# A fused four-layer kernel on one core: another order of steps in the engines' tables

## The chip, the core and the metric

The kernel runs on one core of a Trainium2 chip. A core has five engines, each with its own stream of instructions: TensorE (PE in the rows, with its weight loads as PEld) multiplies matrices, VectorE (DVE) and ScalarE (ACT) work element by element, GpSimd (POOL) does slow elementwise work and issues scattered transfers, and SyncE (SP) issues transfers. They wait for one another by semaphores only. The metric is the device time of one execution in microseconds (us), lower being better.

## The reference

Sixteen sequences of 512 tokens with 128 channels go through four layers, each followed by a residual sum and a layer norm:

```
x = layernorm(x + rwkv6_attention(x))      # low-rank mixes, decayed linear attention, 2 heads of 64
x = layernorm(x + prototype_moe(x))        # 8 small experts of 32, top 2, all computed
x = layernorm(x + min_gru(x))              # gated recurrence along the tokens
x = layernorm(x + capacity_moe(x))         # 8 experts of 512, top 2, at most 2048 tokens each
```

The attention layer forms five mixed inputs per token (w, k, v, r, g), products of them with five weight matrices, and a linear attention whose state decays per channel. The second and fourth layers choose two of eight experts by a score. The fourth layer's rank of a token within its expert counts over all tokens before it, so its tokens are scattered into slots by expert first, and its experts run after that.

## The kernel before, in words

The work has three stages. In the first, all sixteen sequences ("rows", j = 0 to 15) go through the first three layers and the routing of the fourth, and each row's tokens are scattered to their experts' slots. Then come 32 expert tiles of 512 tokens, and last the sum of each token's two parts with the final layer norm. The change touches the first stage alone.

The first stage is a software pipeline of 20 turns (i = 0 to 19). Its stages are MIX (mixed inputs and their products), WKV (linear attention and first norm), FFN (second layer), GRU (third layer, routing, scatter) and PICK (the top-2 choice for the second and the fourth layer at once). Each is cut into numbered steps, and each engine has a table of entries (stage, step, lag): in turn i the engine does that step for row i - lag, in the order of the table. The first five turns and the last four are written out, and turns 5 to 15 are a loop on each engine. There is no barrier between turns, so an entry at the end of a table with lag 0 and one at the start with lag 1 stand at the same place. The order is a table of numbers. An engine takes its instructions strictly in that order and stops at the first whose semaphores are not there, whatever stands behind it.

What one turn does around the change, by its lines:

- TensorE: r's product (L728, needs the fourth mixed input and `exp_w` read out of the same bank), v's product (L732), the ranks of routed tokens (L885 to L888, needs `chosen` from VectorE), the transposed expert weights (L842), gate's product (L737), the expert weights spread over channels (L848, needs `expert_wt` copied by ScalarE), the attention's first level (L757 with `recep_u`), the second layer's output (L852 to L855, needs `hid` from VectorE), six more levels of attention (L757), state products (L801), the second layer's input products (L838, twice), w's and k's products (L722, L724).
- VectorE: for each level a masked copy (L1136) and three multiplies (L1124 to L1126), the mixes (L1096), the second layer's output `x2` (L1237), the router's scores (L1194 to L1209), the top-2 choice (L1309 to L1321).
- GpSimd: powers of -0.5 and 0.5 (L1334: `gn_rstd`, `ln1_rstd`, `ln2_rstd`, `ln3_rstd`, the long `rc` and `rc_rstd`), the five additions that finish the mixed inputs (L1340), the addition of destinations (L1369, L1371) and eight scattered transfers per row (L1383).
- ScalarE: all activations (helper line L898), in the order `tanh_h`, `half_h`, `td_hid`, `exp_w`, `decay`, squares `wkv_sq`, `key`, `lead`, `recep` and so on.

The chain of the router is `rc` (GpSimd), `rc_sum` (VectorE), `rc_rstd` (GpSimd), `rc_norm`, `scores`, the choice, `chosen` (VectorE), then L885 on TensorE.

Of the kernel before, what the change touches and what calls it, by code (L numbers as in the profile page):

```python
# [59 lines left out]
def build_network(nc, x_t, params, masks, experts, out):  # L60
    with ExitStack() as ctx:
# [493 lines left out]
        def last_act(act):  # L555
# [23 lines left out]
        MIX, WKV, FFN, GRU, PICK = range(5)  # L579
# [3 lines left out]
        PE_ORDER = (  # L583
            (WKV, 0, 1), (FFN, 11, 3), (WKV, 18, 2), (WKV, 1, 1), (MIX, 2, 0), (FFN, 12, 3), (WKV, 2, 1),
            (MIX, 3, 0), (WKV, 20, 2), (WKV, 3, 1), (FFN, 13, 3), (MIX, 4, 0), (GRU, 0, 3), (GRU, 1, 3),
            (WKV, 21, 2), (WKV, 4, 1), (MIX, 5, 0), (WKV, 5, 1), (FFN, 0, 2), (FFN, 1, 2), (MIX, 6, 0),
            (WKV, 6, 1), (GRU, 4, 3), (FFN, 3, 2), (MIX, 7, 0), (WKV, 7, 1), (MIX, 8, 0), (WKV, 8, 1),
            (WKV, 9, 1), (GRU, 6, 3), (FFN, 5, 2), (WKV, 10, 1), (MIX, 9, 0), (MIX, 11, 0), (MIX, 13, 0),
            (GRU, 9, 3), (FFN, 9, 2), (FFN, 10, 2), (MIX, 16, 0),
        )  # L590
        ACT_ORDER = (
            (FFN, 11, 3), (WKV, 19, 2), (MIX, 2, 0), (WKV, 20, 2), (GRU, 0, 3), (GRU, 1, 3), (WKV, 21, 2),
            (FFN, 0, 2), (FFN, 1, 2), (GRU, 4, 3), (WKV, 7, 1), (FFN, 4, 2), (WKV, 8, 1), (GRU, 6, 3),
            (FFN, 6, 2), (MIX, 8, 0), (MIX, 10, 0), (WKV, 12, 1), (MIX, 12, 0), (PICK, 1, 3), (MIX, 13, 0),
            (MIX, 14, 0), (FFN, 9, 2), (MIX, 16, 0),
        )
        DVE_ORDER = (
            (MIX, 0, 0), (WKV, 0, 1), (MIX, 1, 0), (WKV, 18, 2), (WKV, 1, 1), (GRU, 12, 4), (FFN, 12, 3),
            (WKV, 19, 2), (WKV, 2, 1), (MIX, 3, 0), (MIX, 20, 1), (WKV, 3, 1), (FFN, 13, 3), (MIX, 4, 0),
            (WKV, 21, 2), (WKV, 4, 1), (GRU, 1, 3), (MIX, 5, 0), (GRU, 2, 3), (WKV, 5, 1), (GRU, 3, 3),  # L600
            (FFN, 1, 2), (MIX, 6, 0), (WKV, 6, 1), (GRU, 5, 3), (FFN, 2, 2), (MIX, 7, 0), (WKV, 7, 1),
            (WKV, 9, 1), (FFN, 4, 2), (GRU, 7, 3), (FFN, 6, 2), (PICK, 0, 3), (FFN, 8, 2), (GRU, 11, 3),
            (WKV, 13, 1), (FFN, 10, 2), (FFN, 11, 2),
        )
        POOL_ORDER = (
            (WKV, 21, 2), (MIX, 4, 0), (GRU, 16, 4), (GRU, 5, 3), (FFN, 2, 2), (MIX, 5, 0), (FFN, 5, 2),
            (GRU, 10, 3), (MIX, 6, 0), (MIX, 7, 0), (MIX, 8, 0), (WKV, 13, 1), (FFN, 12, 2),
        )

        FILL = 5  # L610
# [873 lines left out]
```

## Time and profile before

| | us |
|---|---|
| median of 3 runs | 1275.88 (1270.29 to 1279.22) |
| profiled execution, its own time | 1281.75 |
| its span | 1280.0 |
| first stage, until the last scatter's issue | about 989 |
| turns of the loop, from one L885 to the next | 53.3 to 56.1 |

The span is 1.75 us shorter than the profiled execution's own time. Over the span TensorE is busy 76%, VectorE 61%, GpSimd 47% and ScalarE 44%. These are averages over three unlike stages, so the first stage is read from its own turns. In a timeline row the bracket tells how long the engine had been idle before the instruction, and what it waited for.

### The profile page before, as it was taken

How to read it: one execution, taken by the hardware profiler on the slowest of the kernel's cores; microseconds unless marked ns; L12 is line 12 of the kernel's file. 1: busy time of each engine (PE TensorE's matmuls, PEld its weight loads, DVE VectorE, ACT ScalarE, POOL GpSimd, SP SyncE). 2: the span in 40 equal slices, each digit the busy share in tenths (PEclk: the TensorE clock that was granted, in tenths of full speed). 3: DMA queues.
4: the chain of work that ended last, by engine and by line, in shares of the span. 5: the costliest groups of instructions: out<-in, count | busy, mean ns of one | idle time of the engine just before them, and what ended most of it. 6: DMA issues, size and time to landing. Idle time of an engine off the chain costs nothing. (4 is left out here: it accounts for less than half of the span.)

```text
span 1280.0 us, 23375 instructions
## 1 busy us (share of the span) xinstructions
PE 969.7 (76%) x7952; PEld 625.0 (49%) x7952; DVE 783.6 (61%) x2141; ACT 563.0 (44%) x1436; POOL 607.2 (47%) x500
## 2 busy tenths in 40 slices
PE   4666988878798787988879888786651899999700
PEld 1333545445455444555545454454421688888600
DVE  4535657676666766667676676745222677777556
ACT  0233344343443434344342443523411688888525
POOL 1114146273553726447263562724524166666676
PEclk8989979898898988989898898976755899999955
DMA  9920001100010100101101010010000233333165
GB/s 198 172 51 9 26 10 43 34 26 35 14 41 9 49 31 19 41 8 41 33 25 36 13 41 25 23 49 8 10 5 16 57 86 106 90 99 98 52 219 183
DMA packets 48466, 68.20 MB, mean 53 GB/s; under 512 B 6390, under 2 KB 31296, under 8 KB 48288
## 3 DMA queue, kind: packets, MB, share of 16 engines
q1 hardware_dynamic: 31776, 48.40, 15.5%
q0 software_dynamic: 8192, 14.97, 3.6%
q10 hardware_dynamic: 8448, 4.20, 1.1%
q8 instruction: 27, 0.44, 0.1%
q14 instruction: 23, 0.19, 0.1%
HBM read 31.49 MB, written 38.01 MB: 54 GB/s over the span
## 5 line engine op out<-in xcount | busy, mean ns | idle before, releaser
L1334 POOL TENSOR_TENSOR ln_rstd<-ln_var,powers 128x4 f32<-128x4 f32 x48 | 55.2, 1149 | 310.4 <-DVE ln_var L1233 196.1
L482 POOL DMA_INDIRECT parts<-tile_out,tile_dest x128 | 137.4, 1073 | 95.4 <-issue 64.5
L1136 DVE COPY_PREDICATED att<-mask,wkv_banks 128x512 f32<-128x512 uint32 x112 | 81.2, 725 | 136.2 <-PE wkv_banks L757 135.8
L1383 POOL DMA_INDIRECT slots_in<-x_rows,slot_scatter x128 | 137.4, 1073 | 51.1 <-issue 51.1
L436 DVE TENSOR_TENSOR act_low<-act_h,act_high 128x512 fp32r<-128x512 f32 x128 | 85.4, 688 | 54.3 <-ACT act_high L386 54.3
L1340 POOL TENSOR_TENSOR mixed<-mixed,x_in 128x512 f32<-128x512 f32 x80 | 86.1, 1093 | 50.6 <-DVE mixed L1096 50.6
L1334 POOL TENSOR_TENSOR rc<-rc_sq,powers 128x32 f32<-128x32 f32 x16 | 87.7, 5483 | 11.1 <-DVE rc_sq L1190 11.1
L757 PE MATMUL wkv_banks<-recep,key 64*64 64x64 f32 x3072 | 68.7, 228 | 20.5 <-DVE key L1126 15.6
L757 PEld LDWEIGHTS wkv_banks<-recep,key 64*64 64x64 f32 x3072 | 55.9, 138 | 56.2 <-issue 54.1
L1334 POOL TENSOR_TENSOR gn_rstd<-gn_var,powers 128x8 f32<-128x8 f32 x16 | 26.7, 1669 | 117.1 <-DVE gn_var L1163 117.1
L386 ACT CAST act_high<-act_h 128x512 fp32r<-128x512 f32 x128 | 76.0, 623 | 0.0
L715 PE MATMUL mix<-lora,lora_bz 128*128 128x512 f32 x128 | 70.0, 632 | 2.2 <-ACT lora L898 2.2
L1096 DVE SCALAR_TENSOR_TENSOR mixed<-mix,par,dx 128x512 f32<-128x512 f32 x80 | 59.8, 747 | 7.7 <-PE mix L715 7.4
L405 ACT ACTIVATE act_h<-wkv_banks,expert_par 128x512 f32<-128x512 f32 x64 | 43.1, 689 | 27.8 <-PE wkv_banks L368 27.8
L337 PE MATMUL tail<-act_high,w_high 128*128 128x512 f32 x128 | 53.0, 414 | 0.0
L339 PE MATMUL tail<-act_high,w_low 128*128 128x512 f32 x128 | 50.4, 394 | 0.0
L898 ACT ACTIVATE ffn_sq<-ffn,small 128x512 f32<-128x512 f32 x16 | 11.0, 689 | 88.7 <-PE ffn L855 88.7
L338 PE MATMUL tail<-act_low,w_high 128*128 128x512 f32 x128 | 50.0, 390 | 0.0
L1153 DVE COPY state<-wkv_banks 64x64 f32<-64x64 f32 x32 | 7.1, 222 | 64.8 <-PE wkv_banks L795 64.3
L728 PE MATMUL mix<-mixed,par 128*128 128x512 f32 x32 | 22.2, 781 | 31.2 <-POOL mixed L1340 31.2
L562 ACT ACTIVATE y_out<-y_rows,shift,last_rstd 128x128 f32<-128x128 f32 x64 | 26.3, 482 | 42.0 <-DVE shift L543 27.2
L405 ACT ACTIVATE act_h<-ffn,expert_par 128x512 f32<-128x512 f32 x64 | 44.7, 698 | 0.0
(270 smaller groups left out, 2661.3 us busy)
## 6 DMA issues: line engine op xcount, KB each, us to landing
slots_in<-empty_slot SPq DMA_DIRECT2D x8, 1040.0 KB, 22.1
tile_in<-slots_in SPq DMA_DIRECT2D x32, 260.0 KB, 2.7
parts<-no_output SPq DMA_DIRECT2D x16, 512.0 KB, 3.6
part_in<-parts SPq DMA_DIRECT2D x16, 512.0 KB, 4.6
expert_par<-experts SPq DMA_DIRECT2D x8, 514.5 KB, 4.5
x_in<-x_t SPq DMA_DIRECT2D x16, 256.0 KB, 2.6
x_res<-x_t SPq DMA_DIRECT2D x16, 256.0 KB, 2.8
out_dram<-y_out ACTq DMA_DIRECT2D x16, 256.0 KB, 2.8
```

The source lines that it names most:

```text
L337: mm(down_bank[:, :], w2_of(w_high, s, k), act_high[:, b, k, :], start=(k == 0), stop=False)
L386: nc.scalar.copy(act_high[:, b, m, :], act_h[:, b, m, :]).then_inc(sem["act_high_ready"], 1)
L405: nc.scalar.activation(act_h[:, b, m, :], up_banks[m][:, :], ACT.Gelu, bias=b1_of(s, m)).then_inc(sem["act_ready"], 1)
L436: v.tensor_tensor(act_low[:, b, m, :], act_h[:, b, m, :], act_high[:, b, m, :], ALU.subtract).then_inc(sem["act_split_ready"], 1)
L482: nc.gpsimd.indirect_dma_start(parts, bass.IndirectOffsetOnAxis(ap=tile_dest[:, u, r:r + 1], axis=0), tile_out[:, b, r, :], None, bounds_c ...
L715: mm(ps[:, :], lhs, rhs, start=True, stop=True).then_inc(sem["miu_ps"], 1)
L757: last = mm(by_head[q * 64:q * 64 + 64, h, c, :], key[h * 64:h * 64 + 64, tok], right[h * 64:h * 64 + 64, tok], start=True, stop=True)
L1096: stt(mixed[:, f, :], (mix0, mix1)[f % 2][:, :], p("lam", f, f + 1), dx[:, :], ALU.add, ALU.mult).then_inc(sem["mixed_part"], 1)
L1136: v.copy_predicated(att[:, :, :, :], mask[:, step, :].unsqueeze(1).unsqueeze(1).to_broadcast([P, HEADS, SUB, 64]), by_head).then_inc(sem[" ...
L1334: return g.tensor_tensor(out, in_, powers[:, which, 0:n], ALU.pow)
L1340: g.tensor_tensor(mixed[:, f, :], mixed[:, f, :], x_in[:, 1:T + 1], ALU.add).then_inc(sem["mixed_ready"], 1)
L1383: g.indirect_dma_start(slots_in, bass.IndirectOffsetOnAxis(ap=slot_scatter[:, n * SUB + c:n * SUB + c + 1], axis=0), x3_rows[:, n, c, :], ...
```

## The change

The four tables get another order of the same steps. No instruction, tile or wait is added or removed. On TensorE gate's product stands ahead of the spread expert weights, the state products ahead of the second input product of the second layer, and that layer's first products earlier among the attention's levels. On GpSimd the mixed inputs' additions are spread out and the additions of destinations move to the turn's start, one lag later. On ScalarE `x1`, `key_rows`, `td_hid`, the squares and `recep` move ahead of neighbours. On VectorE the second norm's variance goes behind an attention level, and the router's first sum behind a mix.

```diff
         PE_ORDER = (
...
-            (WKV, 21, 2), (WKV, 4, 1), (MIX, 5, 0), (WKV, 5, 1), (FFN, 0, 2), (FFN, 1, 2), (MIX, 6, 0),
+            (WKV, 21, 2), (WKV, 4, 1), (MIX, 5, 0), (FFN, 0, 2), (WKV, 5, 1), (MIX, 6, 0), (FFN, 1, 2),
...
-            (GRU, 9, 3), (FFN, 9, 2), (FFN, 10, 2), (MIX, 16, 0),
+            (GRU, 9, 3), (FFN, 9, 2), (MIX, 16, 0), (FFN, 10, 2),
         )
...
         POOL_ORDER = (
-            (WKV, 21, 2), (MIX, 4, 0), (GRU, 16, 4), (GRU, 5, 3), (FFN, 2, 2), (MIX, 5, 0), (FFN, 5, 2),
-            (GRU, 10, 3), (MIX, 6, 0), (MIX, 7, 0), (MIX, 8, 0), (WKV, 13, 1), (FFN, 12, 2),
+            (WKV, 13, 2), (GRU, 10, 4), (FFN, 12, 3), (MIX, 4, 0), (WKV, 21, 2), (GRU, 16, 4), (MIX, 5, 0),
+            (GRU, 5, 3), (FFN, 2, 2), (MIX, 6, 0), (FFN, 5, 2), (MIX, 7, 0), (MIX, 8, 0),
         )
```

On TensorE at the end of a turn (mix0 holds gate's product, ffn0 and ffn1 the spread weights):

```order
 L842 MATMUL ffn1<-par,expert_w3 24x128 x4
+L737 MATMUL mix0<-mixed,par 128x512
 L848 MATMUL ffn0<-expert_wt,exact 128x512
 L848 MATMUL ffn1<-expert_wt,exact 128x512
-L737 MATMUL mix0<-mixed,par 128x512
 L626 REGISTER_ALU
 L626 COMPARE_AND_BRANCH
```

Gate's product now stands between the transposed expert weights and the product that waits for their copy.

On GpSimd, one turn from the first norm's power on, before:

```order
L1334 TENSOR_TENSOR ln1_rstd<-ln1_var,powers 128x4
L1340 TENSOR_TENSOR mixed<-mixed,x_in 128x512
L1383 DMA slots_in<-x3_rows,slot_scatter 16384x130 x8
L1334 TENSOR_TENSOR ln3_rstd<-ln3_var,powers 128x4
L1334 TENSOR_TENSOR rc<-rc_sq,powers 128x32
L1340 TENSOR_TENSOR mixed<-mixed,x_in 128x512
L1334 TENSOR_TENSOR rc_rstd<-rc_sum,powers 128x8
L1369 TENSOR_TENSOR x3_rows<-dest,no_output 128x8
L1371 TENSOR_TENSOR dest<-dest,dest_step 128x8
L1340 TENSOR_TENSOR mixed<-mixed,x_in 128x512 x3
```

And the same stretch now, beginning one power earlier:

```order
L1334 TENSOR_TENSOR ln2_rstd<-ln2_var,powers 128x4
L1340 TENSOR_TENSOR mixed<-mixed,x_in 128x512
L1334 TENSOR_TENSOR ln1_rstd<-ln1_var,powers 128x4
L1383 DMA slots_in<-x3_rows,slot_scatter 16384x130 x8
L1340 TENSOR_TENSOR mixed<-mixed,x_in 128x512
L1334 TENSOR_TENSOR ln3_rstd<-ln3_var,powers 128x4
L1334 TENSOR_TENSOR rc<-rc_sq,powers 128x32
L1340 TENSOR_TENSOR mixed<-mixed,x_in 128x512
L1334 TENSOR_TENSOR rc_rstd<-rc_sum,powers 128x8
L1340 TENSOR_TENSOR mixed<-mixed,x_in 128x512 x2
```

The first addition now stands ahead of `ln1_rstd`, the second ahead of `ln3_rstd`, the third ahead of `rc_rstd`, and two are left behind it.

On ScalarE before r's product on TensorE, before:

```order
L898 ACTIVATE tanh_h<-ffn,small 128x512
L898 ACTIVATE half_h<-ffn,small 128x512
L898 ACTIVATE td_hid<-mix 128x512
L898 ACTIVATE exp_w<-mix,par 128x512
L916 REGISTER_ALU
L898 ACTIVATE decay<-exp_w 128x512
L898 ACTIVATE wkv_sq,gn_ms<-tail 128x64 x8
L898 ACTIVATE key<-mix 128x512
```

And now:

```order
L898 ACTIVATE tanh_h<-ffn,small 128x512
L898 ACTIVATE half_h<-ffn,small 128x512
L898 ACTIVATE wkv_sq,gn_ms<-tail 128x64 x8
L898 ACTIVATE exp_w<-mix,par 128x512
L916 REGISTER_ALU
L898 ACTIVATE decay<-exp_w 128x512
L898 ACTIVATE key<-mix 128x512
L898 ACTIVATE recep<-mix 128x512
```

The squares now stand ahead of `exp_w`, which r's product on TensorE waits for, and `td_hid` has left this place.

## Rows read from the trace of the kernel before

**Rows 1.** Waits in ten turns: engine, tile, line, releaser: us, times, longest us.

```profile
PE mix L728 <- POOL mixed L1340: 24.1, 11, 2.2
...
PE gru L885 <- DVE chosen L1319: 19.5, 10, 2.6
```

**Rows 2.** Three loop turns, turn 16: length, five engines' busy time, PEclk, DMA share, GB/s.

```profile
449.42:503.92 54.50, 44.97 (x432) 27.09 (x432) 36.34 (x102) 22.38 (x68) 26.97 (x21) 0.91 0.09 29
503.92:560.02 56.10, 48.28 (x432) 28.67 (x432) 36.29 (x102) 22.33 (x68) 26.97 (x21) 0.85 0.09 28
560.02:613.30 53.28, 43.69 (x433) 26.23 (x433) 36.45 (x102) 22.48 (x68) 26.96 (x21) 0.94 0.10 30
831.66:888.06 56.40, 41.40 (x403) 27.25 (x403) 29.38 (x95) 18.02 (x60) 21.89 (x16) 0.71 0.10 32
```

**Rows 3.** Timeline of one turn, TensorE: start us, us, engine, line, tile, count.

```profile
503.92 0.41 PE L885 MATMUL gru<-chosen,par 128*128 128x32 f32 x2 [2.62 <-DVE chosen L1319]
...
507.59 1.19 PE L848 MATMUL ffn<-expert_wt,exact 24*128 24x512 f32 x2 [0.77 <-ACT expert_wt L898]
508.70 2.08 PE L737 MATMUL mix<-mixed,par 128*128 128x512 f32 x2
...
555.43 2.06 PE L728 MATMUL mix<-mixed,par 128*128 128x512 f32 x2 [2.19 <-POOL mixed L1340]
557.29 1.82 PE L732 MATMUL mix<-c_wv,mixed 128*128 128x128 f32 x8
```

**Rows 4.** The same turn on GpSimd.

```profile
529.16 1.01 POOL L1334 TENSOR_TENSOR ln_rstd<-ln_var,powers 128x4 f32<-128x4 f32 x1 [5.55 <-DVE ln_var L1174]
530.13 1.09 POOL L1340 TENSOR_TENSOR mixed<-mixed,x_in 128x512 f32<-128x512 f32 x1
...
543.36 5.47 POOL L1334 TENSOR_TENSOR rc<-rc_sq,powers 128x32 f32<-128x32 f32 x1
...
550.77 2.06 POOL L1334 TENSOR_TENSOR rc_rstd<-rc_sum,powers 128x8 f32<-128x8 f32 x1 [0.88 <-DVE rc_sum L1200]
...
553.25 3.18 POOL L1340 TENSOR_TENSOR mixed<-mixed,x_in 128x512 f32<-128x512 f32 x3
```

**Rows 5.** The same turn on VectorE.

```profile
530.20 0.69 DVE L1178 TENSOR_TENSOR x_rows<-tail,ln_rstd 128x512 f32<-128x512 f32 x1 [1.12 <-POOL ln_rstd L1334]
...
543.46 0.47 DVE L1126 TENSOR_TENSOR key<-key,total 128x256 f32<-128x256 f32 x1
...
552.86 0.23 DVE L1205 TENSOR_TENSOR rc_norm<-rc_cen,rc_rstd 128x64 f32<-128x64 f32 x1 [1.09 <-POOL rc_rstd L1334]
...
553.40 0.98 DVE L1207 TENSOR_TENSOR rc_norm<-rc_norm 128x32 f32<-128x32 f32 x1
554.42 1.01 DVE L1209 TENSOR_TENSOR scores<-rc_norm,router_shift 128x32 f32<-128x32 f32 x1
555.35 1.62 DVE L1225 SCALAR_TENSOR_TENSOR tanh_h<-tanh_h,half_h 128x512 f32<-128x512 f32 x1
556.90 0.21 DVE L1309 TENSOR_REDUCE best<-scores 128x8 f32<-128x64 f32 x1
```

**Rows 6.** VectorE in turn 16, where GpSimd has no mixed input to add.

```profile
883.40 0.23 DVE L1205 TENSOR_TENSOR rc_norm<-rc_cen,rc_rstd 128x64 f32<-128x64 f32 x1 [1.08 <-POOL rc_rstd L1334]
...
883.93 0.19 DVE L1207 TENSOR_TENSOR rc_norm<-rc_norm 128x32 f32<-128x32 f32 x1
...
884.87 0.21 DVE L1309 TENSOR_REDUCE best<-scores 128x8 f32<-128x64 f32 x1
```

**Rows 7.** ScalarE ahead of r's product in the turn of rows 3.

```profile
553.23 0.63 ACT L898 ACTIVATE decay<-exp_w 128x512 f32<-128x512 f32 x1
...
555.34 0.65 ACT L898 ACTIVATE key<-mix 128x512 f32<-128x512 f32 x1
```

**Rows 8.** TensorE in turns 16 and 17.

```profile
862.51 1.03 PE L757 MATMUL wkv_banks<-recep,key 64*64 64x64 f32 x32 [2.19 <-DVE key L1126]
...
894.23 2.08 PE L852 MATMUL ffn<-x,folded 128*128 128x512 f32 x2 [1.02 <-DVE hid L1230]
```

More of the change, by code:

```diff
@@ L585, in build_network @@
             (MIX, 3, 0), (WKV, 20, 2), (WKV, 3, 1), (FFN, 13, 3), (MIX, 4, 0), (GRU, 0, 3), (GRU, 1, 3),
-            (WKV, 21, 2), (WKV, 4, 1), (MIX, 5, 0), (WKV, 5, 1), (FFN, 0, 2), (FFN, 1, 2), (MIX, 6, 0),
+            (WKV, 21, 2), (WKV, 4, 1), (MIX, 5, 0), (FFN, 0, 2), (WKV, 5, 1), (MIX, 6, 0), (FFN, 1, 2),
             (WKV, 6, 1), (GRU, 4, 3), (FFN, 3, 2), (MIX, 7, 0), (WKV, 7, 1), (MIX, 8, 0), (WKV, 8, 1),
-            (WKV, 9, 1), (GRU, 6, 3), (FFN, 5, 2), (WKV, 10, 1), (MIX, 9, 0), (MIX, 11, 0), (MIX, 13, 0),
@@ L589, in build_network @@
-            (GRU, 9, 3), (FFN, 9, 2), (FFN, 10, 2), (MIX, 16, 0),
+            (WKV, 9, 1), (GRU, 6, 3), (WKV, 10, 1), (FFN, 5, 2), (MIX, 9, 0), (MIX, 11, 0), (MIX, 13, 0),
+            (GRU, 9, 3), (FFN, 9, 2), (MIX, 16, 0), (FFN, 10, 2),
         )
         ACT_ORDER = (
-            (FFN, 11, 3), (WKV, 19, 2), (MIX, 2, 0), (WKV, 20, 2), (GRU, 0, 3), (GRU, 1, 3), (WKV, 21, 2),
-            (FFN, 0, 2), (FFN, 1, 2), (GRU, 4, 3), (WKV, 7, 1), (FFN, 4, 2), (WKV, 8, 1), (GRU, 6, 3),
-            (FFN, 6, 2), (MIX, 8, 0), (MIX, 10, 0), (WKV, 12, 1), (MIX, 12, 0), (PICK, 1, 3), (MIX, 13, 0),
@@ L595, in build_network @@
-            (MIX, 14, 0), (FFN, 9, 2), (MIX, 16, 0),
+            (MIX, 16, 1), (FFN, 11, 3), (WKV, 19, 2), (MIX, 2, 0), (WKV, 20, 2), (GRU, 0, 3), (WKV, 21, 2),
+            (GRU, 1, 3), (FFN, 0, 2), (FFN, 1, 2), (GRU, 4, 3), (WKV, 7, 1), (WKV, 8, 1), (MIX, 8, 0),
+            (FFN, 4, 2), (GRU, 6, 3), (FFN, 6, 2), (WKV, 12, 1), (MIX, 10, 0), (MIX, 12, 0), (MIX, 13, 0),
+            (PICK, 1, 3), (MIX, 14, 0), (FFN, 9, 2),
         )
         DVE_ORDER = (
-            (MIX, 0, 0), (WKV, 0, 1), (MIX, 1, 0), (WKV, 18, 2), (WKV, 1, 1), (GRU, 12, 4), (FFN, 12, 3),
@@ L599, in build_network @@
-            (WKV, 19, 2), (WKV, 2, 1), (MIX, 3, 0), (MIX, 20, 1), (WKV, 3, 1), (FFN, 13, 3), (MIX, 4, 0),
+            (MIX, 0, 0), (WKV, 0, 1), (MIX, 1, 0), (WKV, 18, 2), (WKV, 1, 1), (WKV, 19, 2), (WKV, 2, 1),
+            (FFN, 12, 3), (GRU, 12, 4), (MIX, 3, 0), (MIX, 20, 1), (WKV, 3, 1), (FFN, 13, 3), (MIX, 4, 0),
             (WKV, 21, 2), (WKV, 4, 1), (GRU, 1, 3), (MIX, 5, 0), (GRU, 2, 3), (WKV, 5, 1), (GRU, 3, 3),
-            (FFN, 1, 2), (MIX, 6, 0), (WKV, 6, 1), (GRU, 5, 3), (FFN, 2, 2), (MIX, 7, 0), (WKV, 7, 1),
@@ L602, in build_network @@
-            (WKV, 9, 1), (FFN, 4, 2), (GRU, 7, 3), (FFN, 6, 2), (PICK, 0, 3), (FFN, 8, 2), (GRU, 11, 3),
-            (WKV, 13, 1), (FFN, 10, 2), (FFN, 11, 2),
+            (MIX, 6, 0), (FFN, 1, 2), (WKV, 6, 1), (GRU, 5, 3), (FFN, 2, 2), (MIX, 7, 0), (WKV, 7, 1),
+            (WKV, 9, 1), (FFN, 4, 2), (GRU, 7, 3), (FFN, 6, 2), (PICK, 0, 3), (WKV, 13, 1), (FFN, 8, 2),
+            (GRU, 11, 3), (FFN, 10, 2), (FFN, 11, 2),
         )
         POOL_ORDER = (
-            (WKV, 21, 2), (MIX, 4, 0), (GRU, 16, 4), (GRU, 5, 3), (FFN, 2, 2), (MIX, 5, 0), (FFN, 5, 2),
```

## The prediction, made before the changed kernel ran

> **What bounds the kernel now.** I read the list of waits first, then the loop's turns one by one, then the timelines of one turn on four engines. In ten turns TensorE waits twice per turn for something long: 2.19 us for the fourth mixed input ahead of r's product, and 1.95 us a turn (19.5 over 10) for `chosen` ahead of L885 [rows 1]. The rest of its waits in a loop turn are shorter than a microsecond. The second wait carries the turn, because everything that TensorE does up to the next `x2` is queued behind L885. The first does not: r's and v's products end before TensorE's wait of 2.62 us for `chosen` even begins [rows 3]. So the cycle to follow is this: `chosen`, TensorE's queue from L885 on, the attention levels and `x2`, `ln1_rstd` on GpSimd, scatter, `rc`, `rc_rstd`, then VectorE's scores and choice, and `chosen` again.
>
> GpSimd is the busy part of its second half: from `ln1_rstd` at 529.16 to the end of the last addition at 556.43 it has hardly a gap [rows 4]. VectorE's part between `rc_rstd` and the choice is stretched: L1207, L1209 and L1225 take 0.98, 1.01 and 1.62 us and end with, or just behind, the three additions that GpSimd runs from 553.25 on [rows 4, 5]. In turn 16, without additions, L1207 takes 0.19, and the way from L1205 to the choice takes 884.87 - 883.40 = 1.47 us instead of 556.90 - 552.86 = 4.04 [rows 5, 6]. So the collision of these adds with VectorE costs 2.57 us in each loop turn, on the cycle.
>
> The turns differ by TensorE's clock alone. Granted clocks of 0.94, 0.91 and 0.85 mean 6.4, 9.8 and 16.8 us at the lower of the two levels (1.2 of 2.4 GHz; twice the missing share times the turn), and the turns last 53.28, 54.50 and 56.10 us [rows 2]. That is (56.10 - 53.28) / (16.8 - 6.4) = 0.27 us per us at the low level, 11.0 us of it per turn on average. It fell after the two idle stretches around r's product, and came back while TensorE was busy.
>
> **The change, part by part.** Nothing is added or removed, so every term is a wait.
>
> *Gate's product ahead of the spread weights (TensorE).* Today L848 waits 0.77 us for the copy of the transposed weights, and gate's product (2.08 us at the low level) stands behind it [rows 3]. In the new order that product covers the copy: -0.77 us between L885 and the attention's first level. The cover it gave to VectorE's `hid` shrinks to that level's 32 products. With no cover at all, L852 waited 1.02 us in turn 17 [rows 8]. The level lasts about that long at the low clock, so I charge nothing, and 0.4 as the other end.
>
> *GpSimd's first addition, ahead of `ln1_rstd`.* It leaves the stretch between `ln1_rstd` and the scatter (1.09 us, at 530.13) and runs while VectorE works on an attention level, which `x2` is queued behind [rows 4]. There its collision is new. Today it lies beside L1178, which reads PSUM and takes its usual 0.69 us, so such an instruction is not held [rows 5]. The level's masked copy reads PSUM too, its three multiplies read SBUF twice like L1207. I charge the length of one addition less one such instruction, 1.09 - 0.69 = 0.40 us. The ends are 0 (all of it beside instructions that read PSUM) and 1.09. Up to `x2` that leaves -0.77 + 0.40 = -0.37 us.
>
> *Second addition ahead of `ln3_rstd`, third ahead of `rc_rstd`.* From `ln1_rstd` to the end of `rc`, one addition is taken out and one put in: 0. Between `rc` and `rc_rstd` GpSimd waits 0.88 us for `rc_sum` [rows 4], and the third addition takes the place that the second has now: 0, with 0.3 either way.
>
> *Two additions left behind `rc_rstd`, destinations gone.* VectorE is now held by two additions, 2 x 1.06 = 2.12 us (3.18 for three, [rows 4]), and then needs 884.87 - 883.93 = 0.94 us from L1207 to the choice [rows 6]: 3.06 instead of 4.04. I take -0.9. The ends are 0, should other collisions replace the lost one, and -2.57.
>
> *ScalarE's squares ahead of `exp_w`, r's product.* The squares take 555.34 - 553.23 - 0.63 = 1.48 us [rows 7]. `exp_w`, which was done by 553.23, ends near 554.7, so r's product starts only some 0.7 us earlier than today's 555.43 [rows 3]: the wait for GpSimd becomes one for ScalarE. Off the cycle, it costs nothing as long as v's product ends ahead of `chosen`. The margin is the 2.62 us for which TensorE waits there, less the 1.3 us by which `chosen` comes earlier, plus the 0.7: about 2 us.
>
> *First products of the second layer earlier, state products ahead of the second one (TensorE), and ScalarE's and VectorE's other swaps.* VectorE works without a gap through the attention's last levels, so the earlier products shorten nothing in a loop turn: 0. In turn 16, TensorE idles 2.19 us for VectorE's `key` ahead of a level [rows 8], where the second layer's first product now fits: -1.5 once, between 0 and -2.19. The second norm's variance, later by one level on VectorE, still leads to its power just in time for TensorE: 0.
>
> **The sum.** A turn loses 0.37 + 0.9 = 1.27 us. That holds in the turns with a row in MIX and one in GRU, i = 3 to 15, thirteen of them: 16.5 us, and with turn 16, 18 us. Against the profiled execution's 1281.75 this gives 1263.7. The median of the runs shown is 5.9 us below that execution, and from the median I get 1275.88 - 18 = **1258 us**. A measurement of this kernel can tell about 1% from no change (its runs spread over 0.7%), and 1% below is 1263.
>
> **A rule weighed.** VectorE's L1126 began 0.10 us after the 5.47 us power `rc` and took 0.47 us [rows 4, 5], so a power does not hold it, whereas an addition does. The Trainium skill ("SBUF — State Buffer", "Who interferes with whom") says that a VectorE instruction with two SBUF inputs contends with a GpSimd instruction that reads SBUF, and that whoever issues first keeps the shared port for the whole instruction. For the additions the trace agrees (L1207's 0.98 against 0.19); for the power, which reads SBUF as well, it does not. By that rule the power, which starts earlier relative to VectorE's last level now, would hold three multiplies for some 5 us each turn, and the time would be near 1323.
>
> **The rivals.**
>
> *The low clock lasts longer (slower).* The new order could leave TensorE's clock down for more of the stretch behind L885, where its queue is the cycle: gate's wide product is moved away from the narrow products that follow. Turn 16 has a granted clock of 0.71, low for 32.7 of 56.40 us [rows 2]. With low time doubled, 11 us more at 0.27 is +3.0 a turn, net +1.73, thirteen times, less 1.5: 1297 us. It decides from 1.27 / 0.27 = 4.7 us more of low time per turn. Against it: the idle stretches become no longer and 0.77 us of idle goes. Chance 0.11.
>
> *The low clock lasts shorter.* If each turn came out like the 53.28 us one, 1.35 us below the mean of the three [rows 2], it would be 2.62 a turn and 1240 us. For it: less idle. Against it: both long waits stay, slightly shorter. Chance 0.12.
>
> *The additions hold VectorE as much as before.* In their new places two or three of them meet the multiplies of the levels. With the upper end of the first (+0.32 up to `x2`) and nothing saved behind `rc_rstd`, the sum is +4 - 1.5: 1278 us. For it: VectorE is nearly full there. Chance 0.12.
>
> *r's product becomes late.* If the squares and what stands ahead of them on ScalarE push v's product past `chosen`, TensorE gives the 0.9 back, and 13 x 0.37 + 1.5 = 6 us are left: 1270 us. It decides from a delay of 2 us. Chance 0.09.
>
> *GpSimd's powers hold VectorE for their whole length.* 13 x 5 us on top of the forecast is 1323 us, against L1126's 0.47 us [rows 5]. Chance 0.02.
>
> **How the numbers follow.** The forecast keeps 0.54. By its own terms (0 to 1.09 for the first addition, part of the ends behind `rc_rstd`) it reaches from 1248 to 1268, and some seven tenths of it lie below 1263: 0.39. With the shorter clock, faster by over 1% has 0.5. Slower by over 1% (above 1289) is most of the longer clock, and the held powers: 0.1. The rest, 0.4, is within 1%. The range runs from 1239 to 1283: it takes in the forecast, the late product, the additions' case and most of the shorter clock.
>
> **What would show it.** In a loop turn of the changed kernel L737 should follow L842 with no wait, and L848 stand without one; the way from L1205 to L1309 should be near 3.1 us; the wait ahead of r's product should name ScalarE's `exp_w`; turns should last 52 to 55 us, three lengths by the clock as now. I am wrong on the first addition if `x2` comes no earlier after L885, and wrong on the whole if granted clocks per turn differ from 0.85 to 0.94.

## The result and the profile after

The changed kernel takes **1233.17 us** (median of four runs) against 1277.38 in the same comparison: a ratio of **0.9649**, 95% interval 0.9613 to 0.9685. One of the four took 1273.45 us at a granted clock of 0.853 (the others 1227.64 to 1235.08 us at 0.882 to 0.890); the ratio leaves it out, and no trace tells where its clock fell. The forecast was 1258, the range 1239 to 1283. The profiled execution took 1227.64 us, its span 1225.8 (before: 1280.0). The gain is more than twice the forecast.

Where it lies: from the first L885 to the end of turn 16, thirteen turns, the span is 49.7 us shorter. Ahead of them 6.3 us are gone; behind them 1.8 us more are spent. The sum is the 54.2 us between the two spans. Nine turns in the middle of the loop, before and then after (a row of the windows view: stretch, its length, busy time of TensorE, its weight load, VectorE, ScalarE, GpSimd, granted clock, DMA share, GB/s):

```profile
285.57:777.09 491.52, 410.73 (x3888) 245.88 (x3889) 327.10 (x910) 201.45 (x604) 242.71 (x189) 0.90 0.09 29
```

```profile
277.20:734.61 457.41, 384.75 (x3888) 240.44 (x3888) 329.54 (x911) 201.90 (x603) 239.49 (x189) 0.95 0.10 31
```

A turn went from 491.52 / 9 = 54.61 to 457.41 / 9 = 50.82 us, and the mean granted clock from 0.90 to 0.95. As in the prediction, a share missing from 1.00 means twice that share of the time at the lower of two levels (1.2 of 2.4 GHz): 10.9 us of a turn before, 5.1 after. VectorE and GpSimd have the same work in both. TensorE's busy time falls by 26 us with the same 3888 products, because fewer of them run at the low level.

Turns of the changed kernel one by one, the last row turn 16 (these answer to [rows 2]):

```profile
478.09:533.71 55.62, 46.77 (x432) 28.45 (x432) 36.61 (x103) 22.39 (x67) 26.57 (x21) 0.88 0.08 28
533.71:584.35 50.64, 43.18 (x433) 27.20 (x433) 36.61 (x103) 22.52 (x67) 26.62 (x21) 0.93 0.09 31
584.35:634.16 49.81, 42.14 (x432) 26.26 (x432) 36.62 (x103) 22.38 (x67) 26.61 (x21) 0.97 0.10 32
634.16:683.98 49.82, 40.47 (x433) 25.43 (x433) 36.64 (x103) 22.39 (x67) 26.61 (x21) 1.00 0.10 32
...
784.41:832.07 47.66, 32.43 (x403) 23.48 (x403) 29.00 (x96) 17.39 (x59) 21.37 (x16) 0.90 0.12 38
```

Most turns last 49.8 or 50.6 us; before, no turn ahead of the loop's end was under 53.1. Two of the thirteen are as slow as before, at a clock of 0.88 (from 171.03 and from 478.09, 55.4 and 55.6 us). Turn 16 lost 8.7 us, and its clock rose from 0.71 to 0.90.

TensorE in the turn from 584.35 (timeline rows: start us, us, engine, line, tile, count, idle time before it and its releaser), answering to [rows 3]:

```profile
584.35 0.41 PE L885 MATMUL gru<-chosen,par 128*128 128x32 f32 x2 [0.87 <-DVE chosen L1319]
...
585.51 0.61 PE L842 MATMUL ffn<-par,expert_w 128*24 128x128 f32 x4
585.96 1.02 PE L737 MATMUL mix<-mixed,par 128*128 128x512 f32 x2
586.91 0.73 PE L848 MATMUL ffn<-expert_wt,exact 24*128 24x512 f32 x2
...
588.79 1.12 PE L852 MATMUL ffn<-x,folded 128*128 128x512 f32 x2 [0.51 <-DVE hid L1230]
...
631.10 1.12 PE L728 MATMUL mix<-mixed,par 128*128 128x512 f32 x2 [1.40 <-ACT exp_w L898]
632.33 1.16 PE L732 MATMUL mix<-c_wv,mixed 128*128 128x128 f32 x8
```

L737 and L848 follow without a wait, as forecast. The wait ahead of L885 is 0.87 us here, where it was 2.62 in the turn of [rows 3]. In the low turn of [rows 3] gate's product took 2.08 us; at the full clock it takes 1.02.

### The profile page after: what moved, and what is told of

It reads as the page before. It is cut to its first block and busy times, and to the rows that moved or that the text cites. A ratio compares the mean times of both kernels' runs of the same rounds, so it can differ in the third digit from the quotient of the medians.

```text
span 1225.8 us, 23364 instructions
## 1 busy us (share of the span) xinstructions
PE 933.8 (76%) x7952; PEld 620.3 (51%) x7952; DVE 784.8 (64%) x2141; ACT 563.8 (46%) x1436; POOL 602.1 (49%) x500
## 5 line engine op out<-in xcount | busy, mean ns | idle before, releaser
L1334 POOL TENSOR_TENSOR ln_rstd<-ln_var,powers 128x4 f32<-128x4 f32 x48 | 49.0, 1021 | 275.9 <-DVE ln_var L1233 210.4
L1383 POOL DMA_INDIRECT slots_in<-x_rows,slot_scatter x128 | 133.0, 1039 | 50.3 <-issue 50.3
L1340 POOL TENSOR_TENSOR mixed<-mixed,x_in 128x512 f32<-128x512 f32 x80 | 91.9, 1157 | 66.1 <-DVE mixed L1096 65.8
L715 PE MATMUL mix<-lora,lora_bz 128*128 128x512 f32 x128 | 73.3, 659 | 2.2 <-ACT lora L898 2.2
L1334 POOL TENSOR_TENSOR rc_rstd<-rc_sum,powers 128x8 f32<-128x8 f32 x16 | 32.7, 2046 | 24.4 <-DVE rc_sum L1200 24.4
```

The costliest lines, as they stand in the source:

```text
L1334: return g.tensor_tensor(out, in_, powers[:, which, 0:n], ALU.pow)
L1340: g.tensor_tensor(mixed[:, f, :], mixed[:, f, :], x_in[:, 1:T + 1], ALU.add).then_inc(sem["mixed_ready"], 1)
L1383: g.indirect_dma_start(slots_in, bass.IndirectOffsetOnAxis(ap=slot_scatter[:, n * SUB + c:n * SUB + c + 1], axis=0), x3_rows[:, n, c, :], ...
```

## Experiments

Two theories of the gain. **Clock** (A in the expectations): the order itself is worth little, and nearly all of the gain is time that TensorE no longer spends at the low level. **Waits** (B in those of numbers 1 to 4, 7 and 8): the shorter waits are the gain, as in the prediction's sum, only larger. Several kernels add *fillers*: products of the identity with a parameter tile into a PSUM bank, ahead of a wait, which nobody reads. They lengthen TensorE's work, change nothing that is computed, and take idle time away from it. Each ratio is against runs of the kernel before taken beside it (medians of 1272.71 us for numbers 1 to 4, 1279.58 for 5 to 8, 1278.86 for 9 to 12), so kernels are compared by their ratios. L885 holds the ranks' products; the expectations of numbers 9, 11 and 12 call them the state products, which are L801.

**1. Fillers alone, in the order of before.** Two 512-column fillers ahead of r's product (L728) and two ahead of L885:

```diff
+                if step == 7:
+                    pe.wait_ge(sem["proto_sq_ready"], j + 1)
+                    pe.wait_ge(sem["router_step"], ROUTER_STEPS * j + 1)
+                    for n in range(2):
+                        mm(ffn1[:, :], p("ident"), par[:, 0:T], start=True, stop=True)
+                if step == 8:
+                    ... the same two products
```

> The kernel before with its own tables, and on TensorE four products more per turn that nobody reads: the identity times 512 columns of parameters into ffn1, two ahead of r's product and two ahead of the ranks (L885), where TensorE waits 2.19 and 2.62 us. They lengthen no wait on the cycle (about 1 us each at the full clock). Theory A, the gain is the clock: TensorE fell to its low level because it idled in those two places, so the fillers alone should cut the low time per turn from 11 us to under 5, turns to 51 to 52.5 us, and the time to 1225 to 1250 us. Theory B, the gain is in the waits and the clock only follows: no gain, 1275 to 1290 us, and the low time stays near 11 us per turn.

Measured: 1247.50 us, ratio 0.9805 (0.9769 to 0.9842); nine turns of 52.99 us on average at a clock of 0.94. The time lies in the range of Clock, though the low time of some 6 us a turn is above its 5. More work in an unchanged order took a little over half of the gain.

**2 and 3. One engine's new table alone**, the others as before.

```diff
  PE_ORDER of the change, ACT, DVE and POOL of before
-            (GRU, 9, 3), (FFN, 9, 2), (FFN, 10, 2), (MIX, 16, 0),
+            (GRU, 9, 3), (FFN, 9, 2), (MIX, 16, 0), (FFN, 10, 2),
```

> The kernel before with TensorE's new table alone. Theory A: 0.77 us of idle go behind L885, but both long waits around r's product stay, so the low time shrinks only partly, to 5 to 9 us per turn; 1240 to 1262 us. Theory B: 0.77 us in 13 turns and 1.5 once, 1265 us, with low time near 11 us.

```diff
  POOL_ORDER of the change, PE, ACT and DVE of before
-            (WKV, 21, 2), (MIX, 4, 0), (GRU, 16, 4), ...
+            (WKV, 13, 2), (GRU, 10, 4), (FFN, 12, 3), (MIX, 4, 0), (WKV, 21, 2), (GRU, 16, 4), ...
```

> The kernel before with GpSimd's new table alone. Theory A: the wait for chosen shrinks by 0.9 us, 0.77 us behind it stay; low time 5 to 10 us per turn, 1245 to 1264 us. Theory B: 0.9 us less 0.2 to 0.4 for the first addition's collision, in 13 turns: 1268 us, with low time near 11 us. In both, the way from L1205 to the choice takes 3.1 us instead of 4.0.

Measured: TensorE's table 1254.33 us, 0.9848 (0.9812 to 0.9883), clock of the nine turns 0.94; GpSimd's table 1274.96 us, 1.0006 (0.9984 to 1.0028), clock 0.88. With GpSimd's table alone the way from L1205 to the choice was 3.12 us, as the prediction's term has it, and the 0.9 us saved bought nothing. The first time lies in the range of Clock; the second in neither's (1245 to 1264, and 1268). Number 2 has one turn with no low time, and no filler:

```profile
275.86:325.73 49.87, 40.71 (x433) 25.16 (x433) 36.37 (x102) 22.38 (x68) 27.08 (x21) 1.00 0.10 32
```

**4. The changed kernel without gate's swap.**

```diff
-            (GRU, 9, 3), (FFN, 9, 2), (MIX, 16, 0), (FFN, 10, 2),
+            (GRU, 9, 3), (FFN, 9, 2), (FFN, 10, 2), (MIX, 16, 0),
```

> The changed kernel with gate's product put back behind the spread weights, all else as changed. Theory A: the idle 0.77 us behind the transposed weights comes back and brings part of the low time with it, 5 to 9 us per turn; 1245 to 1270 us. Theory B: 13 times 0.77 us, 1243 us, with low time as in the changed kernel (under 4 us per turn).

Measured: 1250.93 us, 0.9823 (0.9795 to 0.9850), against 0.9649 for the whole change. This lies in the range of Clock. The ratios are 0.0174 apart, 22 us: a pause of 0.77 us per turn costs 1.7 us in each of 13 turns. TensorE's timeline and, behind it, half microseconds of the same place:

```profile
600.06 0.61 PE L842 MATMUL ffn<-par,expert_w 128*24 128x128 f32 x4
601.44 0.85 PE L848 MATMUL ffn<-expert_wt,exact 24*128 24x512 f32 x2 [0.77 <-ACT expert_wt L898]
```

```profile
601.00:601.50 0.50, 0.06 (x1) 0.09 (x1) 0.33 (x2) 0.29 (x1) 0.20 (x1) 1.00 0.00 0
601.50:602.00 0.50, 0.50 (x2) 0.20 (x2) 0.06 (x1) 0.00 (x0) 0.00 (x0) 0.82 0.00 0
602.00:602.50 0.50, 0.50 (x2) 0.28 (x2) 0.50 (x1) 0.00 (x0) 0.00 (x0) 0.50 0.00 0
```

The clock column goes from 1.00 to 0.50 right behind the pause. It does so near this place in every turn of this kernel; in the changed kernel it stands at 1.00 there in most turns.

**5. The order of before with more fillers**: four of 256 columns ahead of r's product, five ahead of L885, one between L842 and L848. Against number 1:

```diff
-                    for n in range(2):                      (512 columns)
+                    for n in range(4):                      (256 columns, ahead of r's product)
+                    for n in range(5):                      (256 columns, ahead of L885)
+                    mm(ffn0[:, 0:T // 2], p("ident"), par[:, 0:T // 2], start=True, stop=True)
                     pe.wait_ge(sem["wt_ready"], j + 1)
```

> The kernel before with its own tables and finer fillers on TensorE, products of the identity with 256 columns of parameters that nobody reads (about 0.5 us each at the full clock): four ahead of r's product (wait 2.19 us), five ahead of L885 (2.62), one between the transposed expert weights and the spread ones (0.77). They leave under 0.5 us of idle in each place. Theory A (idle there takes the clock down): low time per turn from 6 us with the coarser fillers to under 4, turns of 50.5 to 51.5 us, 1228 to 1246 us. Theory B (the clock follows the length of the turn, not the idle): low time stays at 6 us or more, turns 53 us or more. Under both, the turns without low time show what the order before takes at the full clock; the changed order takes 49.81 there.

Measured: 1232.34 us, 0.9670 (0.9626 to 0.9714): the changed kernel's time, without any of the change, and in the range of Clock. Its turns:

```profile
579.13:629.30 50.17, 45.05 (x453) 28.68 (x453) 36.35 (x102) 22.36 (x68) 26.98 (x21) 1.00 0.10 32
475.73:527.44 51.71, 46.60 (x453) 29.27 (x453) 36.34 (x102) 22.36 (x68) 26.96 (x21) 0.97 0.09 31
```

This shows the order's own worth: at the full clock a turn takes 50.17 us in the old order and 49.82 in the new one, 0.35 us apart. The turn of number 2 takes 49.87 there, so that TensorE's table alone makes nearly all of it. The prediction's waits were to give 1.27.

**6. The changed kernel with fillers**: three ahead of r's product, one ahead of L885, three at the end ahead of the last attention level.

```diff
+                    if step == LEVELS:
+                        for n in range(3):
+                            mm(tail[:, 0:T // 2], p("ident"), par[:, 0:T // 2], start=True, stop=True)
```

> The changed kernel with such fillers (256 columns each): three ahead of r's product (wait 1.40 us at the full clock), one ahead of L885 (0.68), three into the tail bank ahead of the attention's last level (1.81). Theory A: low time per turn from 5.3 us to under 2, hardly a turn above 50.7 us, 1212 to 1228 us. Theory B: no gain, 1230 to 1245 us.

Measured: 1226.20 us, 0.9581 (0.9532 to 0.9630). Most turns last 49.8 us, but every third 54.0, with the clock falling about 2 us behind L885. Clock had the time, but not these third turns (hardly a turn above 50.7); the interval overlaps that of the changed kernel.

**7 and 8. The change less one engine's table.**

```diff
  7: POOL_ORDER of before, PE, ACT and DVE of the change
  8: PE_ORDER of before, ACT, DVE and POOL of the change
```

> The changed kernel with GpSimd's table of before, the other three as changed. By my terms it loses the 0.9 us behind rc_rstd less the first addition's 0.2 to 0.4, 13 times: 7 to 9 us, so 1240 to 1243 us if the clock stays as in the changed kernel (theory B). Theory A: the longer wait for chosen (2.6 instead of 0.7 to 1.8 us) brings low time back, 7 to 10 us per turn: 1248 to 1265 us.

> The changed kernel with TensorE's table of before, the other three as changed. Theory A: the idle 0.77 us behind L885 and the waits among the levels come back, low time near 11 us per turn, 1260 to 1278 us. Theory B: 13 x 0.77 + 1.5 = 11.5 us, 1245 us.

Measured: without GpSimd's table 1265.47 us, 0.9895 (0.9860 to 0.9930), clock of the nine turns 0.87; without TensorE's 1280.99 us, 1.0025 (1.0004 to 1.0047), clock 0.90. The parts don't add: TensorE's table gives 1.5% alone, GpSimd's nothing alone, and yet taking GpSimd's from the whole costs 2.5%. In number 7 the wait ahead of L885 is up to 2.6 us again, and the clock falls near L885 in every turn. In number 8 it is up to 3.2 us. Clock has the direction of both; number 7 has more low time than it said (some 14 us a turn against 7 to 10), and number 8 is 3 us above its range.

**9 to 11. Which idle stretch takes the clock down?** The three fillers of number 5 one at a time, in the order of before. All three kernels keep the waits that guard the fillers' bank, those of number 1.

```diff
  9:  +  one 256-column filler between L842 and L848, none elsewhere
  10: +  for n in range(4): ...   ahead of r's product (L728), none elsewhere
  11: +  for n in range(5): ...   ahead of L885, none elsewhere
```

> The kernel before with one half-wide product that nobody reads (256 columns) between the first products of ffn's step 5 (L842) and the transposed expert weights (L848), where TensorE waited 0.77 us for expert_wt; the waits for r and for the state products (2.2 and 2.6 us) stay empty. The clock holds the gain by now; the question is which idle stretch of the turn takes it down. Theory PLACE (the short stretch behind L885, where the state products, the first ffn products and the transposes follow each other with pauses, decides, as it did when TensorE's table alone took it away and the low time fell from 11.3 to 6.8 us per turn): 5 to 8 us low per turn, a turn of 52 to 53 us, 1248 to 1260 us. Theory SUM (only the idle time of a whole turn counts, and 0.3 us of 5.6 is little): 10 to 12 us low, 54.4 us per turn, 1270 to 1280 us.

> The kernel before with four half-wide products that nobody reads ahead of r's product (L728) alone, where TensorE waited 2.2 us for mixed; the wait ahead of L885 (2.6 us) and the one behind it stay. Theory PLACE: this wait lies far from where the clock falls, and GpSimd's table alone, which shortened it from 2.2 to 0.65 us, left the low time at 12.5 us: low 10 to 12.5 us per turn, 1268 to 1280 us. Theory SUM: about 0.9 of 5.6 us of idle time filled, a quarter of the way to the full clock or less: low 8 to 10 us, 1255 to 1268 us.

> The kernel before with five half-wide products that nobody reads ahead of the state products (L885) alone, where TensorE waited 2.6 us for chosen. Theory PLACE: this stretch is the first half of the place where the clock falls; filled, the pause behind it stands alone: low 3 to 7 us per turn, 1240 to 1258 us. Theory SUM: some 1.1 of 5.6 us of idle time filled: low 8 to 10 us, 1255 to 1268 us. Theory ANY (each of the waits is enough to take the clock down, and only all fillers together hold it): low 10 to 12 us here and in the two kernels beside this one, 1268 to 1280 us.

Measured: 1281.16 us, 1.0028 (1.0007 to 1.0049); 1278.48 us, 1.0004 (0.9980 to 1.0029); **1230.32 us, 0.9619 (0.9574 to 0.9664)**. Filling the wait ahead of L885 alone is enough. PLACE holds in that the place decides, and for numbers 10 and 11 it had the direction, though number 11 is 10 us below its range; for number 9, 21 us above its range, it named the wrong place. SUM falls: number 11 is 25 us below its range, and number 10 brings the wait for r's input from 2.2 to 0.5 us and gains nothing. ANY falls with number 11. Before, at L885 (half microseconds; the wait runs from 501.3 to 503.9):

```profile
500.50:501.00 0.50, 0.50 (x7) 0.50 (x6) 0.47 (x3) 0.00 (x0) 0.00 (x0) 1.00 0.00 0
502.00:502.50 0.50, 0.00 (x0) 0.00 (x0) 0.44 (x2) 0.00 (x0) 0.00 (x0) 1.00 0.83 320
503.50:504.00 0.50, 0.08 (x1) 0.08 (x1) 0.44 (x3) 0.50 (x2) 0.00 (x0) 1.00 0.00 0
504.00:504.50 0.50, 0.50 (x5) 0.50 (x5) 0.43 (x3) 0.50 (x2) 0.00 (x0) 0.78 0.00 0
504.50:505.00 0.50, 0.50 (x4) 0.50 (x4) 0.47 (x4) 0.13 (x1) 0.00 (x0) 0.50 0.00 0
...
517.50:518.00 0.50, 0.50 (x1) 0.00 (x0) 0.00 (x0) 0.00 (x0) 0.00 (x0) 0.57 0.00 0
518.00:518.50 0.50, 0.50 (x5) 0.36 (x3) 0.00 (x0) 0.29 (x1) 0.00 (x0) 1.00 0.00 0
```

TensorE is idle, the clock falls as its work resumes, and it stays low from 504.3 to 518.0, over a stretch in which everything up to `x2` is queued behind TensorE. Number 11 at the same place, its timeline and two of its half microseconds:

```profile
478.27 1.13 PE L728 MATMUL mix<-mixed,par 128*128 128x512 f32 x2 [2.19 <-POOL mixed L1348]
479.24 1.79 PE L732 MATMUL mix<-c_wv,mixed 128*128 128x128 f32 x8
480.82 3.29 PE L846 MATMUL ffn<-par 128*128 128x256 f32 x10
483.95 0.30 PE L893 MATMUL gru<-chosen,par 128*128 128x32 f32 x2
...
486.35 0.69 PE L856 MATMUL ffn<-expert_wt,exact 24*128 24x512 f32 x2 [0.77 <-ACT expert_wt L906]
486.97 1.13 PE L737 MATMUL mix<-mixed,par 128*128 128x512 f32 x2
```

```profile
479.50:480.00 0.50, 0.50 (x5) 0.50 (x4) 0.47 (x3) 0.00 (x0) 0.00 (x0) 0.50 0.00 0
...
487.00:487.50 0.50, 0.50 (x2) 0.26 (x2) 0.50 (x2) 0.00 (x0) 0.50 (x1) 1.00 0.00 0
```

The fillers (L846) run up to the ranks' products (here L893). The waits of 2.19 and 0.77 us stand as before. The clock still falls behind the first, at 479.4, but is back by 482.8, ahead of L893, and passes the 0.77 us pause at 1.00. So, in all turns of number 11 but one, neither of those two waits takes it down behind L893 once the third is filled. In number 4, where 0.73 us ahead of L885 are idle too, the same 0.77 us stands ahead of a fall. A wait of 0.68 us ahead of L885 without the pause (the changed kernel, turn from 634.16) went with no fall. So in these kernels neither of the two short waits had a price of its own; the two together had.

**12. The changed kernel with more fillers**: four ahead of r's product and four ahead of L885, eight there for the last two rows, three ahead of the last attention level as in number 6. Against number 6:

```diff
-                    for n in range(3):
+                    for n in range(4):
...
-                    for n in range(1):
+                    for n in range(8 if isinstance(j, int) and j >= B - 2 else 4):
```

> The changed kernel with four half-wide products that nobody reads ahead of r's product and four ahead of the state products (eight in the last two turns), and three ahead of the last attention level at the end of the program. Its earlier form with three and one had turns of 49.8 us with no low time, and every third turn of 54.0 us with 10.2 us low. By the clock theory the third turn loses its low time, since the wait ahead of L885 (0.7 to 1.9 us) is now filled: nine turns at 49.8 to 50.2 us instead of 51.2 us, -1 us each over 13 turns, from 1226 to 1212 to 1220 us. By the rival (the third turn is slow for another reason, or the added products delay r and the state products by more than they save): 1226 to 1235 us.

Measured: **1211.00 us**, 0.9460 (0.9413 to 0.9507), faster than the changed kernel's 0.9649, the intervals apart, and 1 us below what the clock theory said. The nine turns last 50.07 us on average, and the third turn's slowness is gone:

```profile
425.15:474.94 49.79, 45.29 (x454) 29.30 (x454) 36.60 (x103) 22.35 (x67) 26.60 (x21) 1.00 0.10 32
474.94:524.74 49.80, 45.25 (x454) 29.29 (x454) 36.61 (x103) 22.35 (x67) 26.61 (x21) 1.00 0.10 32
524.74:575.56 50.82, 46.56 (x454) 30.33 (x455) 37.52 (x109) 22.34 (x67) 27.44 (x22) 0.97 0.09 31
```

TensorE is busy for 45.3 of 49.8 us instead of 40.5 (the changed kernel's turn at 1.00), and the turn is not lengthened by it.

## Why the prediction was wrong

**The step that failed** is "Nothing is added or removed, so every term is a wait". With it the sum left the low time of 11.0 us a turn as it was and put its change at nothing; the runs show 10.9 us before and 5.1 after, and in that 3.4 of the 3.8 us that a turn lost. The prediction had this as the rival "the low clock lasts shorter", at a chance of 0.12. The rival had the right mechanism, and its 1240 us was the nearest of all cases. Against it stood "both long waits stay, slightly shorter". The wait ahead of L885 did stay in every turn, but went from up to 2.6 us to between 0.6 and 1.9 us. Experiment 11 shows that filling this wait alone is enough to hold the clock, and number 4 that the 0.77 us pause behind it counts when the wait is short. I treated both as waits with a length, when their worth is the clock behind them. Waits after in the stretch from 200 to 740 us, with eleven waits ahead of L885 (engine, tile, line, releaser: us, times, longest us), answering to [rows 1]:

```profile
PE mix L728 <- POOL mixed L1340: 15.5, 8, 1.9
PE gru L885 <- DVE chosen L1319: 12.8, 11, 1.9
...
PE mix L728 <- ACT exp_w L898: 4.7, 3, 1.9
```

**How the gain divides.** 54.61 - 50.82 = 3.79 us a turn. The order at the full clock is 0.35 of it (50.17 against 49.82). The other 3.44, nine tenths, is time at the low level. Turn 16 shows the same, larger: I forecast -1.5 for its wait, and it lost 8.7 with the clock going from 0.71 to 0.90. In the old order with fillers (number 11) it lasts 46.36 us at 0.96.

**The price of low time was too small.** I took 0.27 us per us from two turns that are both partly low. That line puts a turn without low time at 53.28 - 0.27 x 6.4 = 51.6 us; experiment 5 has one at 50.17. The real price depends on the place. Three turns with the same mean clock of 0.97, so some 3 us low: 51.71 against 50.17, where it falls behind L885 (number 5: 1.5 us). 51.11 against 50.10 in number 11, where it falls ahead of it (1.0 us). And 49.81 against 49.82 in the changed kernel, where it falls at 625.0, far behind `x2` (nothing). A mean clock per turn hides that.

**Gate's product ahead of the spread weights**, -0.77: no wait is left there, as said. But at the full clock it is worth less than half of that. `x2` starts 17.65 and 17.74 us behind L885 in the old order (numbers 11 and 5), and 17.40 in the turn of number 2, which has the swap with the other tables of before: 0.25 to 0.34 us. Most of its worth of 22 us (number 4), or 1.7 a turn, is clock. L852's wait for `hid` is 0.51 us, a little above my other end of 0.4.

**GpSimd's first addition**, +0.40: up to `x2` the whole order is 0.05 to 0.14 us faster than the old one (17.60 against 17.65 and 17.74), where I had -0.37. Against number 2 it is 0.20 us slower, which is what the three other tables cost there, the addition's collision among it; the collision alone was not measured. The addition itself took 1.47 us instead of 1.09.

**Behind `rc_rstd`**, -0.9: the way from L1205 to the choice is 630.98 - 627.85 = 3.13 us; I said 3.06. But the two additions now hold L1205 and L1206, where three held L1207, L1209 and L1225. VectorE after, answering to [rows 5]:

```profile
614.81 1.39 DVE L1124 TENSOR_TENSOR total<-total 128x8 f32<-128x8 f32 x1
...
618.09 0.24 DVE L1124 TENSOR_TENSOR total<-total 128x4 f32<-128x4 f32 x1
618.59 0.41 DVE L1126 TENSOR_TENSOR key<-key,total 128x256 f32<-128x256 f32 x1
...
627.85 1.11 DVE L1205 TENSOR_TENSOR rc_norm<-rc_cen,rc_rstd 128x64 f32<-128x64 f32 x1 [1.09 <-POOL rc_rstd L1334]
628.99 1.01 DVE L1206 TENSOR_TENSOR rc_norm<-rc_norm,router_scale 128x64 f32<-128x64 f32 x1
630.04 0.19 DVE L1207 TENSOR_TENSOR rc_norm<-rc_norm 128x32 f32<-128x32 f32 x1
...
630.98 0.21 DVE L1309 TENSOR_REDUCE best<-scores 128x8 f32<-128x64 f32 x1
```

**Second and third additions**, 0 with 0.3 either way: this is where most of the 0.9 went. GpSimd after, answering to [rows 4]:

```profile
615.06 1.11 POOL L1340 TENSOR_TENSOR mixed<-mixed,x_in 128x512 f32<-128x512 f32 x1
617.04 1.04 POOL L1334 TENSOR_TENSOR ln_rstd<-ln_var,powers 128x4 f32<-128x4 f32 x1 [0.86 <-DVE ln_var L1256]
618.07 5.42 POOL L1334 TENSOR_TENSOR rc<-rc_sq,powers 128x32 f32<-128x32 f32 x1
623.46 1.08 POOL L1340 TENSOR_TENSOR mixed<-mixed,x_in 128x512 f32<-128x512 f32 x1
625.75 2.06 POOL L1334 TENSOR_TENSOR rc_rstd<-rc_sum,powers 128x8 f32<-128x8 f32 x1 [1.22 <-DVE rc_sum L1200]
```

The second addition runs beside L1124, which takes 1.39 us (0.15 for the same line in number 5); then GpSimd waits 0.86 us for VectorE's variance, and 1.22 instead of 0.88 for `rc_sum`. `rc_rstd` begins 41.40 us behind L885, where the old order at the full clock has 40.85 (number 5). 0.55 of the 0.91 us gained are lost on the way, and the choice comes 0.36 us earlier.

**r's product** waits for `exp_w` in 3 of 11 turns (1.40 us above) and for `mixed` in 8, so the forecast that it would wait for ScalarE came true in part. It is not late: that part held, though on less margin than I said. The wait that follows r's and v's products is 2.62 us in two turns of three and 0.96 in the third, that of [rows 3] (ahead of the L885 at 560.08), and I took 2.62 for it. **The powers** do not hold VectorE for their length: L1124 and L1126 take 0.24 and 0.41 us beside the 5.42 us of `rc`. The Trainium skill ("SBUF — State Buffer", "Who interferes with whom") says that whoever issues first keeps the ports that VectorE and GpSimd share for the whole instruction. The rows agree for the additions and not for this power.

The prediction named its own end: wrong on the whole if the clocks per turn left 0.85 to 0.94. They reach from 0.88 to 1.00, and the turns from 47.7 to 55.6 us instead of 52 to 55. What stays open: how the other tables help. Number 3 shows that GpSimd's alone leaves the wait ahead of L885 at up to 2.0 us and the clock at 0.88, number 7 that the change loses most of its gain without it. ScalarE's and VectorE's tables were not run alone, and that the changed kernel's shorter wait ahead of L885 holds the clock in most turns but not in two is seen and not explained.

## What to carry to other kernels

Before summing waits in a pipelined loop, find what a turn takes with no low time in it, and where in the turn the clock falls: the wait just ahead of a chain that runs through TensorE is worth more than its length. Unread products in that one wait are a cheap test, and here a cheap repair: five per turn gave 3.8% without any new order (number 11). Price low time by its place, not by the mean clock of a turn.

## What the runs showed of the hardware that was not expected

- Behind a wait of 2.6 us the clock fell for up to 13.7 us of work (504.3 to 518.0), and a pause of 0.77 us could stand just ahead of a fall (number 4). Behind the same 0.77 us it did not fall once 3.29 us of fillers ran ahead (number 11).
- Filling the wait ahead of r's product, 2.2 us, changed the time by a ratio of 1.0004 (0.9980 to 1.0029); filling the one of 2.6 us ahead of L885 by 0.9619 (0.9574 to 0.9664).
- VectorE's L1124, eight elements wide, took 1.39 us beside GpSimd's addition and 0.24, at four elements, beside its power; number 5 has 0.15 for either.
